# Down weights cast into ring slots; x in SyncE's queue; later chunks of x transposed by transfers

### What does this kernel compute?

```
xn = (x - mean(x)) / sqrt(var(x) + 1e-5)              # x: 32 x 2048 x 1024, f32
q, k, v = xn @ wq.T, xn @ wk.T, xn @ wv.T             # 16 heads of 64
s[i, j] = (q_i . k_j) * gamma_h ** (i - j)  for i >= j, else 0
y = groupnorm_per_head(s @ v, over all positions) * gn_w + gn_b
attn = y @ wo.T
h = silu(xn @ (w_gate/127).T) * (xn @ (w_up/127).T)   # int32 weights, 3072 hidden
out = x + attn + h @ (w_down/127).T
```

### What does the change do?

GpSimd's queue now holds the 12 first weight units and the 24 gate and up units alone; x, the constants and the query decay go through SyncE's queue, x tiles 4 to 8 behind named weight units. In the first two chunks the 16 down and output units are cast from f32 or int32 straight into their ring slots, each time anew; in the second chunk SyncE's queue also writes each of them from its slot to `s_w`, from where all later chunks load them as before. The 12 casts of value, query and key weights into `s_w` move from chunks 0 and 1 to chunks 2 and 3. At the start the four value groups of the first half of the columns stand between the transposes of x, and the other four behind them. The x of chunks 1 to 3 of the first sequence is turned by DMA transposes on ScalarE's queue, so that 24 groups of four matmuls each (L406) and their evictions fall away. Only part of the state buffer is zeroed at the start.

```diff
-X0_BEFORE_UNIT = {4: 4, 6: 5, 8: 6, 10: 7}
-X0_BEFORE_GU = {0: 8, 1: 9, 2: 10, 3: 11, 8: 12, 9: 13, 10: 14, 11: 15}
+X0_BEHIND_UNIT = {4: 3, 5: 4, 6: 6, 7: 8, 8: 11}
...
+FIRST_ORDER = (("XT", 0), ("XT", 1), ("V", 0), ("XT", 2), ("V", 1), ("XT", 3), ("V", 2), ("V", 3))
...
-        return (0, 2, 4, 6, 1, 3, 5, 7)
+        return (1, 3, 5, 7)
...
-    for mt in range(4):
-        for half in range(2):
-            put(("XT", 0, mt, half), 0, "av"[half])
+    for kind, mt in FIRST_ORDER:
+        if kind == "XT":
+            put(("XT", 0, mt, 0), 0, "a")
+            put(("XT", 0, mt, 1), 0, "v")
+        else:
+            put(("V", 0, 2 * mt), 0, "v")
...
-                if turns_x and 2 <= k < 10:
-                    put(("XT", n + 1, (k - 2) // 2, k % 2), 0, "a")
...
+        def cast_into_slot(u):
+
+            r = u - NA
+            return 0 <= r < 2 * PER_CHUNK and r % PER_CHUNK >= NGU
+
         def arrived(e, u):
 
             if u < NA:
                 e.wait_ge(d_first[u], 16)
+            elif cast_into_slot(u):
+                e.wait_ge(d_cast[(u - NA) % PER_CHUNK - NGU], 16 * ((u - NA) // PER_CHUNK + 1))
             else:
-                e.wait_ge(d_ring[u % R], 16 * (u // R + (1 if u % R >= NA else 0)))
+                e.wait_ge(d_ring[u % R],
+                          16 * sum(v >= NA and not cast_into_slot(v)
+                                   for v in range(u % R, u + 1, R)))
...
+        def released(e, u):
+
+            s, r = u // PER_SEQ, u % PER_SEQ
+            if r < 4:
+                e.wait_ge(p_grp, table[("V", NCH * s + 3, 7)].index + 1)
+            elif r < NA:
+                e.wait_ge(p_grp, table[("K", NCH * s + 3, r - 4)].index + 1)
+            else:
+                n, f = NCH * s + (r - NA) // PER_CHUNK, (r - NA) % PER_CHUNK
+                if f < NGU:
+                    e.wait_ge(p_grp, table[("U", n, f)].index + 1)
+                else:
+                    ch, j = (f - NGU) // 8, (f - NGU) % 8
+                    e.wait_ge(p_d, half_done(n, ch) + (4 * j + 4 if j < 7 else 35))
+                    if n == 1:
+                        e.wait_ge(d_dn[(f - NGU) // 4], 64)
...
+            def load_x0(t):
+                if t in X0_BEHIND_UNIT:
+                    e.wait_ge(d_first[X0_BEHIND_UNIT[t]], 16)
+                if t >= 6:
+                    e.wait_ge(a_ln, t - 5)
+                e.dma_start(out=x0[t % 6][:], in_=dram["x"][0, 128 * t:128 * (t + 1), :],
+                            ).then_inc(d_x0[t % 6], 16)
+
+            load_x0(0)
             for t, nm in ((ident, "ident"), (epsb, "epsb")):
                 e.dma_start(out=t[:], in_=dram[nm]).then_inc(d_c0, 16)
-            e.wait_ge(d_first[3], 16)
+            load_x0(1)
+            load_x0(2)
+            load_x0(3)
+            for t, nm in ((vdec, "vdec"), (mask, "mask"), (g128, "g128")):
+                e.dma_start(out=t[:], in_=dram[nm]).then_inc(d_c1, 16)
+            e.dma_start(out=qdec[:], in_=dram["qdec"]).then_inc(d_qdec, 16)
+            for t in range(4, 16):
+                load_x0(t)
...
-                        if n == 0 and f % 4 == 0:
-                            e.wait_ge(d_dn[f // 4], 64)
-                        load(unit_d(n, 0, f), NA + NGU + f)
+                        u = unit_d(n, 0, f)
+                        if n == 1:
+                            arrived(e, u)
+                            e.dma_start(out=s_w[NA + NGU + f], in_=ring[u % R][:]).then_inc(
+                                d_dn[f // 4], 16)
+                        elif n > 1:
+                            if n == 2 and f % 4 == 0:
+                                e.wait_ge(d_dn[f // 4], 64)
+                            load(u, NA + NGU + f)
...
-            for ch in range(2):
-                for j in range(8):
-                    src = dram["w_dn"][6 * ch + j] if j < 6 else dram["w_o"][2 * ch + j - 6]
-                    f = 8 * ch + j
-                    e.dma_start(out=s_w[NA + NGU + f], in_=src,
-                                max_dma_last_dim=4096).then_inc(d_dn[f // 4], 16)
             for n in range(NSEQ * NCH - 1):
                 s, c = n // NCH, n % NCH
                 if n < 2:
+                    for f in range(ND):
+                        u, ch, j = unit_d(n, 0, f), f // 8, f % 8
+                        released(e, u - R)
+                        e.dma_start(
+                            out=ring[u % R][:],
+                            in_=dram["w_dn"][6 * ch + j] if j < 6 else dram["w_o"][2 * ch + j - 6],
+                        ).then_inc(d_cast[f], 16)
+                elif n < 4:
                     for i in range(6):
-                        e.wait_ge(p_grp, table[("U", n, 4 * i + 3)].index + 1)
-                        e.dma_start(out=s_w[6 * n + i], in_=dram["w_a"][6 * n + i],
-                                    ).then_inc(d_qkv, 16)
+                        a = 6 * (n - 2) + i
+                        e.wait_ge(p_grp, table[("U", n, 3 * i + 2)].index + 1)
+                        e.dma_start(out=s_w[a], in_=dram["w_a"][a]).then_inc(d_qkv, 16)
...
-                elif ch == 0 and s == 0:
-                    e.wait_ge(a_ev, table[("XT", n, mt, 1)].rank)
                 elif ch == 0:
-                    e.wait_ge(d_xt[mt], 16 * (n - NCH + 1))
+                    e.wait_ge(d_xt[mt], 16 * n)
...
-                turn_x(0, mt, 0)
-                turn_x(0, mt, 1)
-            e.wait_ge(v_zero, 1)
+            for kind, mt in FIRST_ORDER:
+                if kind == "XT":
+                    turn_x(mt, 0)
+                    turn_x(mt, 1)
+                else:
+                    values(0, 2 * mt)
...
-                        if s == 0 and c + 1 < NCH and 2 <= k < 10:
-                            turn_x(n + 1, (k - 2) // 2, k % 2)
...
-                if t >= 20:
-                    e.wait_ge(d_xt[t % 4], 16 * (t // 4 - NCH))
+                if t >= 8:
...
-                e.wait_ge(p_grp, table[("U", n - NCH, NFM - 1)].index + 1)
+                if n >= NCH:
+                    e.wait_ge(p_grp, table[("U", n - NCH, NFM - 1)].index + 1)
...
+                                turn_by_dma(4 * n + 4 + t)
...
-                            if 2 <= k < 10:
-                                evict_x(n + 1, (k - 2) // 2, k % 2)
...
-            e.memset(W[:], 0.0)
+            e.memset(W[:].rearrange("p (k w) -> p k w", k=NPAIR)[:, :, 0:64], 0.0)
             e.memset(Sb[:], 0.0).then_inc(v_zero, 1)
             e.wait_ge(v_zero, 1)
-            for t in range(5):
-                if t < 4:
-                    ln_stats(t)
+            for t in range(4):
+                ln_stats(t)
                 if t > 0:
                     ln_scale(t - 1)
                 if t > 1:
                     evict_x(t - 2)
+            ln_scale(3)
+            e.wait_ge(d_c1, 16 * 3)
+            evict_v(0, 0)
+            evict_x(2)
+            evict_v(0, 2)
             evict_x(3)
-            e.wait_ge(d_c1, 16 * 3)
+            evict_v(0, 4)
+            evict_v(0, 6)
```

More of the change, by code:

```diff
@@ L118, in plan_groups @@
             n = NCH * s + c
-            turns_x = s == 0 and c + 1 < NCH
             for i in value_order(n):
@@ L222, in build_nc @@
         d_ring = [sem(f"d_ring{i}") for i in range(R)]
+        d_cast = [sem(f"d_cast{i}") for i in range(ND)]
         d_gu = [sem(f"d_gu{i}") for i in range(6)]
@@ L283, in sync_program @@
         def sync_program(e):
+            def load_x0(t):
[6 more added lines that the diff above has]
+            load_x0(0)
             for t, nm in ((ident, "ident"), (epsb, "epsb")):
                 e.dma_start(out=t[:], in_=dram[nm]).then_inc(d_c0, 16)
-            e.wait_ge(d_first[3], 16)
+            load_x0(1)
[6 more added lines that the diff above has]
+                load_x0(t)
             for t, nm in ((gnw, "gnw"), (gnb, "gnb"), (avg, "avg")):
                 e.dma_start(out=t[:], in_=dram[nm]).then_inc(d_c2, 16)
[L290 to L303, removed]
             def load(u, src):
                 if u >= R:
-                    released(u - R)
+                    released(e, u - R)
                 e.dma_start(out=ring[u % R][:], in_=s_w[src]).then_inc(d_ring[u % R], 16)
@@ L348, in gpsimd_program @@
         def gpsimd_program(e):
[L349 to L360, removed]
             for a in range(NA):
[L362 to L365, removed]
                 e.dma_start(out=ring[a][:], in_=dram["w_a"][a]).then_inc(d_first[a], 16)
             for f in range(NGU):
-                if f in X0_BEFORE_GU:
-                    load_x0(X0_BEFORE_GU[f])
                 e.dma_start(out=s_w[NA + f], in_=dram["w_gu"][f],
                             max_dma_last_dim=4096).then_inc(d_gu[f // 4], 16)
-            for ch in range(2):
-                for j in range(8):
-                    src = dram["w_dn"][6 * ch + j] if j < 6 else dram["w_o"][2 * ch + j - 6]
-                    f = 8 * ch + j
-                    e.dma_start(out=s_w[NA + NGU + f], in_=src,
```

(24 more changed lines are left out.)

### What does the profiler show before the change?

How to read it: one execution, slowest core, us unless ns; L and a number is a source line. 1 busy time by engine, 2 the same in 40 slices (tenths; PEclk the granted TensorE clock), 3 DMA queues, 4 the chain that set the end, 5 groups by cost and what they waited for, 6 DMA issues and landing times.

```text
span 3102.1 us, 47303 instructions; the slowest of 8 cores (3089.5 to 3102.1 us)
## 1 busy us (share of the span) xinstructions
PE 3028.3 (98%) x16834; PEld 1424.7 (46%) x17160; DVE 1043.5 (34%) x2190; ACT 684.8 (22%) x1122; POOL 76.9 (2%) x148
## 2 busy tenths in 40 slices
PE   7999799999999999999999999999999999999999
PEld 3554344444454444444444444444444444444444
DVE  6763121222375422221236632212125662111121
ACT  4553111111132311111113321111112341011010
POOL 2200000000000000000000000000000000000000
PEclk9999899999999999999999999999999999999999
DMA  9999999685613566858550358586762145646462
GB/s 190 139 139 190 230 238 232 209 221 181 168 22 67 166 195 204 211 190 241 174 138 19 100 172 217 183 245 166 235 181 77 23 117 181 207 152 207 154 205 87
DMA packets 242655, 517.63 MB, mean 167 GB/s; under 512 B 118560, under 2 KB 118704, under 8 KB 242240
## 3 DMA queue, kind: packets, MB, share of 16 engines
q1 hardware_dynamic: 108432, 390.23, 41.2%
q0 software_dynamic: 24176, 74.01, 12.6%
q10 hardware_dynamic: 109824, 50.35, 8.9%
HBM read 489.35 MB, written 60.82 MB: 177 GB/s over the span
## 4 chain that ended last, share of the span: by engine, by line
PE 95%; issue 1%; DVE 1%; DMA 1%; ACT 1%; another core or an unknown queue 1%; ACTq 0%; DVEq 0%; POOL 0%; POOLq 0%
PE pb L519 42%; PE pb L542 27%; PE pb L437 13%; PE pb L425 7%; PE pb L472 1%; PE pb L490 1%; PE pb L503 1%; PE pb L456 1%; PE pb L562 1%; DMA sb_h<-sb_h 1%; ACTq L680 0%; DVE sb_h L853 0%; ACT sb_Sb L691 0%; PE pb L406 0%
## 5 line engine op out<-in xcount | busy, mean ns | idle before, releaser
L519 PE MATMUL pb<-sb_xnT,sb_ring 128*128 128x512 bf16 x6014 | 1328.2, 380 | 26.8 <-DMA sb_ring<-s_w 19.2
L519 PEld LDWEIGHTS pb<-sb_xnT,sb_ring 128*128 128x128 bf16 x6144 | 600.7, 98 | 744.5 <-issue 26.2
L542 PE MATMUL pb<-sb_ring,sb_h 128*128 128x512 bf16 x2914 | 644.1, 379 | 3.3
L853 DVE SCALAR_TENSOR_TENSOR sb_h<-pb,sb_silu 128x512 bf16<-128x512 f32 x384 | 265.6, 692 | 997.5 <-PE pb L519 960.1
L710 ACT ACTIVATE sb_silu<-pb 128x512 bf16<-128x512 f32 x384 | 229.3, 597 | 1193.1 <-PE pb L519 1192.7
L437 PE MATMUL pb<-sb_xnT,sb_ring 128*128 128x512 bf16 x1974 | 456.8, 380 | 7.9 <-issue 4.3
L542 PEld LDWEIGHTS pb<-sb_ring,sb_h 128*128 128x128 bf16 x2976 | 291.1, 98 | 351.2
L437 PEld LDWEIGHTS pb<-sb_xnT,sb_ring 128*128 128x128 bf16 x2048 | 191.8, 98 | 221.9 <-issue 2.2
L912 DVE TENSOR_TENSOR sb_xr<-pb,sb_xr 128x512 f32<-128x512 f32 x128 | 79.7, 683 | 452.9 <-PE pb L542 429.1
L425 PE MATMUL pb<-sb_ring,sb_xnT 128*128 128x512 bf16 x983 | 226.1, 381 | 4.5 <-issue 3.2
L542 PE MATMUL pb<-sb_ring,sb_yT 128*128 128x512 bf16 x976 | 218.3, 379 | 0.8
(11 more groups left out here) (70 smaller groups left out, 895.3 us busy)
## 6 DMA issues: line engine op xcount, KB each, us to landing
sb_ring<-s_w SPq DMA_DIRECT2D x676, 512.0 KB, 4.4
sb_xr<-x SPq DMA_DIRECT2D x64, 512.0 KB, 7.5
out<-sb_xr POOLq DMA_DIRECT2D x60, 512.0 KB, 7.4
sb_xl<-x ACTq DMA_DIRECT2D x48, 512.0 KB, 7.2
s_w<-w_gu POOLq DMA_DIRECT2D x24, 512.0 KB, 51.2
sb_ring<-w_a POOLq DMA_DIRECT2D x12, 512.0 KB, 28.2
s_w<-w_dn POOLq DMA_DIRECT2D x12, 512.0 KB, 132.6
s_w<-w_a POOLq DMA_DIRECT2D x12, 512.0 KB, 14.7
```

What stands on the lines that cost most here:

```text
L519: mm = e.matmul(out[:], ring[u % R][:, o + 128 * kc:o + 128 * (kc + 1)], xn_tile(n, kc, 0, 512), start=kc == 0, stop=kc == 7)
L542: mm = e.matmul(pb[banks[mt]][:], rows[:, 128 * mt:128 * (mt + 1)], ring[u % R][:, 512 * (kk % 4):512 * (kk % 4 + 1)], start=kk == 0, stop ...
L853: e.scalar_tensor_tensor(h[:, 512 * fm:512 * (fm + 1)], pb[g.bank][:], INV127 * INV127, silu2[:, 512 * (fm % 2):512 * (fm % 2 + 1)], ALU.m ...
```

### What were the times without the change?

| | us |
|---|---|
| time, median of 3 runs | 3105.59 |
| lowest | 3103.94 |
| the profiled execution | 3103.65 |
| its span on the slowest core (core 6) | 3102.1 |
| span of the 8 cores | 3089.5 to 3102.1 |
| TensorE matmuls busy | 3028.3 (98%) |
| VectorE busy | 1043.5 (34%) |
| ScalarE busy | 684.8 (22%) |

### Did it help?

Change in run time: +2.2%.

The change made the kernel slower: 3164.27 to 3191.26 us in four runs (median 3176.87), against 3103.94 and 3105.59 us of the kernel before. The ratio is 1.0218, 95% interval 1.0170 to 1.0266: 2.2% slower, and whether it is over 2% the interval leaves open.

What follows compares the result with a forecast made beforehand. TensorE was taken as all but full behind the first 350 us, so only its earlier losses could be won. From 3105.6 us, 39 us of gains less 8 us of added waits gave about 3075 us, range 3058 to 3100.

Steps and rivals of the forecast that it cites:

- The step that failed: First 250 us: twelve transposes add 59 us of DMA engine time where down casts of 69 us leave, so even.
- The 4.9 us for a tile: DMA engine time booked per transposed tile, from transposes taking 16.3% of 120 us for four tiles.
- The start: First 22 us, TensorE busy 5.28 us: x heading SyncE's queue and value groups between transposes win 7 us.
- The first feed stretch: 309 to 340 us: down casts start behind the feed loads instead of sharing engines with them, winning about 20 us.
- The matmul groups and evictions that fall away: Attention of the later chunks: 24 transposing groups leave TensorE, 9 us, and fewer evictions win 3 us.
- The 0.38 us for a group: TensorE time booked for each of the 24 transposing groups of the later chunks, 9 us together.
- The second chunk's casts and write-backs: Second chunk's feed stretch: about 43 us more transfers in 140 us, mostly hidden by the ring's lead; 8 us of waits added.
- The strongest other way: Those 43 us not hidden, late transposes delaying values by the start's gain: near 3120 us; no own chance, slower overall 0.04.

### Why was the prediction wrong?

The forecast was 3075 us, 1.0% faster; it became 2.2% slower. The main cause: the new DMA transposes, which were booked as free, met the weight casts, took up to 49.6 us to land and up to 23.31 us to issue, and the attention of the first two chunks took 68.9 us longer. The reasons, by what was expected:

**The step that failed: the twelve new transposes were booked as "even".** The prediction set their share of the DMA engines' time, 59 us, against the 69 us of casts that leave the first 250 us, and concluded that they cost nothing. That is a sum of throughput. What set the end was how long one transpose takes when it meets the casts. By the trace of the kernel after, of the eight issued in the first 207 us the median took 30.5 us to land and the slowest 49.6, where the four behind the casts took 3.7; and its issue held ScalarE's in-order sequencer for up to 23.31 us. TensorE waited 55.0 us for the key evictions behind that and 8.2 us for turned x, and ran at a granted clock of about 0.8 from 22 to 207 us. The attention of the first two chunks grew by 56.5 and 12.4 us. That is as much as the 69.8 us by which the span grew; the other gains and losses (start +15.3, third chunk -1.8, feed stretches -23.9 and +13.4, the rest -2.1) come to 0.9 us together.

This is the main cause, shown from both sides: the changed kernel with TensorE's turns put back took 0.9990 (0.9971 to 1.0008) of the time before, and the kernel before with the transposes alone took 3182.29 us in one run, 77 us more than before. That it is the meeting with the casts, and not the transposes as such, is shown by the changed kernel with the 24 gate and up casts held back: ten of the twelve transposes issued in under 2 us, they landed in 6.1 and 4.3 us by the median (before and after 100 us), and the waits for key evictions fell to 7.1 us; the one transpose that met the casts after all took 47.00 us, and its chunk 19.5 us more than before. That it does not take ScalarE's queue is shown by issuing them from SyncE: the wait for key evictions vanished, 64.2 us of waits for turned x took its place, and the time stayed at 3175.59 us (one run). There each issue held SyncE for 16 to 23 us in turn, so how much of the loss is held issue and how much late landing is not told apart.

The time to land stood in the trace of the kernel before, in the very stretch from which the price was taken. From 360 to 480 us its list of DMA issues has (KB left out, then the median us to landing):

```profile
sb_xnT<-sb_xm ACTq DMA_TRANSPOSE x4, 21.6
```

There the casts' queue took 21.3% of the engines' time and the plain loads' queue 67.4%, so engines that others kept full were enough, and loads did most of the filling. In that stretch TensorE did not wait for turned x, and the 21.6 us cost nothing; in the attention of the first sequence the values of the next chunk and ScalarE's evictions stood right behind it.

How a transpose gets so slow beside casts is in the packets. In the first 100 us of the kernel with the casts held back, four transposes ran, and their queue shows:

```profile
q10 hardware_dynamic: 4224, 1.05, 6.7%
```

That is 1056 packets of 250 bytes for one tile, 66 for each of 16 engines. From 100 to 207 us of the kernel after, the casts' queue shows:

```profile
q0 software_dynamic: 4516, 8.69, 69.7%
```

That is 0.697 x 107 us x 16 / 4516 = 0.26 us for one of its packets of 1.9 KB. If each small packet waits for one big one, a tile takes 66 x 0.26 = 17 us, an estimate; the six transposes issued in that stretch landed in 21.7 us by the median. The Trainium skill says in "DMA: Bandwidth & Descriptors", section "Queues, rings and completion order", that an engine goes round between the queues that have work, a whole packet at a time; by that rule a queue of small packets gets the small share that is seen here, if the packets that the profile counts are the ones meant there. The alternation itself was not recorded by any run.

The Trainium skill also says in "Advanced Engine Details and Errata", section "X-Bar Transpose (TRN2)", that transposing transfers are as fast as ordinary ones. Behind the casts (207 to 340 us of the kernel after) the trace comes close to that: a tile of 256 KB landed in 3.7 us, ordinary loads of 512 KB in 3.4 and 3.9 (medians). Beside them (100 to 207 us) it does not: 21.7 us for the tile, 12.2 to 14.8 for the loads of twice its size. For a busy stretch the measurement decides.

The prediction also read its price wrongly. The 4.9 us for a tile came from a queue's share in a stretch where the same queue carried four x loads too; the row above of the four transposes (6.7% of 100 us) gives 6.7 us of all engines, 1.7 us each. The true share is a third of what was booked, and the loss was larger: the share was not the cost.

**The start was to win 7 us, with x at the head of SyncE's queue, and lost 15.3.** The first x tile did land sooner there: its statistics began at 4.83 us instead of 9.02. But GpSimd, with nothing ahead of the weights, issued 12 casts in its first 8 us and 24 more behind them, and all that SyncE issued in that time then ran beside them. The epsilon for the root was there at 12.1 us, the second x tile at 17.6 instead of 14.2, and the decay constants at 35.7, as the chain of waits of the kernel after has it, with the value eviction that waited for them:

```profile
5.26 30.40 DMA sb_g<-g
35.82 0.70 DVE sb_h L828
```

Four kilobytes took 30.40 us. With x and constants back in GpSimd's queue, ahead of the weights, and TensorE's turns back too, the first query projection was at 36.20 us instead of 53.61 and the kernel took 3088.38 and 3096.11 us, against 3104.54 to 3106.64 before.

**The first feed stretch was to win about 20 us, and won 23.9.** TensorE's 19.2 us of waits for ring slots there are gone, and with them the fall of its granted clock to 0.70. This step was right, and so was its reason: the feed loads no longer share the engines with the down casts. With TensorE's turns put back the stretch took 121.8 us against 145.7 before, so the gain does not hang on the transposes.

**The matmul groups and evictions that fall away were to win 12 us in three chunks.** Chunk 2, whose transposes met few casts, won 1.8 us; with the casts held back chunks 0 and 1 won 1.0 us each. So the size was about 4 us rather than 12. The 0.38 us for a group was one of the long rows: eleven of the 17 groups that the chain of waits shows from 50 to 205 us of the kernel before took 0.22 us. And TensorE's busy time fell by less than its groups: it was 53.60 us in the second chunk before, and 53.07 us with the casts held back, with eight groups fewer. Why so little is open.

**The second chunk's casts and write-backs were to cost 8 us, and cost 13.4.** The wait came in the third chunk's feed stretch (11.5 us of TensorE's waits for ring slots): SyncE's loads stood behind 16 write-backs that it issued one after the other as the casts landed, over 73.67 us. It stayed without the transposes (11.5 us with TensorE's turns put back). The mechanism was right, the size too small.

**The strongest other way** was named at 3120 us: the second chunk's 43 us of added transfers not hidden, and the transposes holding up the values by as much as the start gains, 7 us. The transposes' place was right, but the two chunks lost 68.9 us, and ScalarE's queue was not seen at all; of the 43 us, 13.4 showed.

### What carries over to other kernels?

A transfer that something waits for has to be priced by its time to land among what else runs then, not by its share of the engines; look for the same kind of transfer in a busy stretch of the trace, at its time from issue to landing and at its packets. Moving work from a full engine to transfers won a little here where the DMA engines had room (1.8 us in a chunk), and lost much where they were full. And an issue that can block belongs in no queue whose later instructions are urgent. Splitting a start over two queues gives up the order that one queue kept: small constants that the first work needs belong ahead of the bulk, in a queue that holds the bulk back.

### What did the runs show of the hardware that was not expected?

The issue of a DMA transpose held the issuing engine for 1.23 us where the DMA engines had room and for up to 23.31 us on ScalarE, 16 to 23 us on SyncE, where casts kept them full; in the kernel before, at a DMA share of about 1.0 from 356 to 403 us, it was 5.8 to 7.9 us. A constant of 4 KB needed 30.40 us beside casts, and 5.8 us in the kernel before, where it stood ahead of them. And a DMA busy share near 1.00 hides differences: in the kernel before and after it was about 1.0 from 22 to 150 us alike, while TensorE was busy 124.5 us of these 128 in the one and 77.4 in the other.
